# A two-layer graph network on one core: set-up and edge survey in one stage, and a third of the residual rows loaded on chip during layer 1

## The chip, the core and the metric

One core of a Trainium2 chip runs the whole program. The metric is the device time of one execution in microseconds (us). The engines are TensorE (PE in the profile; PEld is its weight load), VectorE (DVE), ScalarE (ACT), GpSimd (POOL) and SyncE (SP). SP, ACT and POOL issue transfers, and 16 DMA engines carry them out.

## What is computed

50000 nodes have 64 features each. 25000 drawn edges are taken in both directions and a self-loop is added for each node, so there are 100000 edges, sorted by destination. Two residual layers follow:

```python
edge_index = jnp.stack([src, dst])
h = relu(layernorm(x))
# layer 0: an MLP on the pair of rows of every edge, summed by the row's node
m = concat([h[src], h[dst]], -1)
m = softplus(m @ W0 + b0); m = softplus(m @ W1 + b1); m = m @ W2 + b2
x = x + segment_sum(m, src, N)
h = relu(layernorm(x))
# layer 1: neighbours summed, two dense layers, batch norm over all nodes
z = h + segment_sum(h[src], dst, N)
z = relu(z @ V1 + c1) @ V2 + c2
z = (z - mean(z, 0)) * rsqrt(var(z, 0) + 1e-5) * gamma + beta
out = x + h + relu(z)
```

## The kernel before

Nodes are handled in 49 blocks of 1024 (`BLOCKS`, `NB`), a block being 8 tiles of 128 rows. The program is a row of stages, each an `nc.Block` in which every engine has its own instruction list. At the end of a stage all engines meet; between engines within a stage only semaphores (`wait_ge`, `then_inc`) order the work.

- The set-up block `setup` (lines 184 to 292). SP issues 20 loads of weights and biases (L285) and then 4 loads into the diagonal blocks of `gw1_s` and `gw2_s` (L290). GpSimd makes `ident`, `earlier`, `pair_mean`, `iota_row` and other constants. VectorE derives `twice`, `slot_hot`, `iota_h`, `iota_two` and `half_mean`, waits for all 20 loads, and then computes an upper bound of the hidden values of layer 0 (`w0_up` to `bound_faults`, L232 to L252) in turns with TensorE and ScalarE.
- `survey()` loads the edge lists `src` and `dst` and a list `next_s` (`dst` shifted by one, with N at its end), each as 125 partitions of 800 (`SURVEY_P`, `COLS`). VectorE runs through about 60 instructions on them, nearly each of which waits for the one before (`link`). It finds for each edge its block, tile and place, and writes five fp16 fields per edge, which SP stores to the table `edge_fields` (L470). After that VectorE counts faults of the structure.
- `prepare()` normalises the nodes block by block and builds from `edge_fields` the tables that the layers gather by. It first makes `iota_tile`, `tile_base` and `tile_sub` on GpSimd (L546 to L550) and `iota_wide` on VectorE (L604); VectorE waits for all four before its first block.
- `edges0()` is layer 0. It also stores `r_t`, the rows x + h that the end of the kernel adds.
- `edges1()` is layer 1. For each block GpSimd issues 9 indirect gathers of 128 rows (L1226), SP loads the block's own rows (`self_rows`, L1213), TensorE sums them by one-hot matrices and applies the two dense layers, and VectorE checks marks and collects statistics. Gathered and own rows have a ring of 4 buffers (`RING`): GpSimd waits for `nodes_summed` of four blocks earlier. The result `z_t` stays on chip.
- `verdict()` sums the faults into `fast_ok`. If it is 1, `finish()` runs, otherwise `general_path()`, which the inputs here do not take.
- `finish()` combines the statistics and then goes through the blocks: ScalarE normalises (`normalise`, L1476), TensorE turns the block back to rows (`turn_back`, L1461), VectorE adds the residual rows (`add`, L1441) and ScalarE's queue stores them (`store`, L1488). SP loads the residual rows of `r_t`, 256 KB a block, four blocks ahead (L1412). `resid` and `outs` have a ring of 4, `y` and the banks two buffers. VectorE's `add` waits for `turned`, for `loaded` and for `stored` of the block four earlier.

The helper `rounds` writes a loop of four blocks per turn with registers; `unrolled` writes every block out.

## Time and profile before

| | us |
|---|---|
| median of 3 runs | 1774.12 |
| lowest and highest run | 1773.20, 1774.54 |
| the profiled execution | 1776.38 |
| its span, from first to last instruction | 1774.5 |

| engine | busy us | share of the span |
|---|---|---|
| TensorE, matmul | 1351.2 | 76% |
| TensorE, weight load | 990.3 | 56% |
| VectorE | 1073.8 | 61% |
| GpSimd | 993.0 | 56% |
| ScalarE | 949.0 | 53% |

The page divides the span into 40 slices of 44 us. Shares of busy time are averages over stages with different limits, so the stages are read one by one. Each row of a timeline gives start, duration, engine, line, operation and tile; in brackets stands how long the engine was idle before and what released it. `SPq` and `ACTq` are the queues of these engines, in which the issue of a transfer is an instruction. A window's row gives busy time and number of instructions of each engine in a stretch, then the clock granted to TensorE as a share of full speed, the mean busy share of the 16 DMA engines, and what they moved.

### The profile page before, as it was taken

What the parts mean: (1) busy time and instruction counts of PE and PEld (TensorE: products, weight loads), DVE (VectorE), ACT (ScalarE), POOL (GpSimd) and SP (SyncE); (2) the same over time, 40 slices, a digit from 0 to 9 for tenths busy, and PEclk for the clock granted to TensorE, in tenths of its full rate; (3) what the DMA queues carried; (4) which work ended last, traced back from release to release, by engine and by line L of the source; (5) the groups of instructions that cost most, each with busy time, mean ns of one, the idle gap of its engine ahead of it and who ended that gap; (6) DMA issues with size and microseconds to landing.
All of it is one profiled execution on the core that took longest, in us unless ns stands there. A gap on an engine that the chain in (4) does not pass through costs nothing. (4 is left out here: it accounts for less than half of the span.)

```text
span 1774.5 us, 38847 instructions
## 1 busy us (share of the span) xinstructions
PE 1351.2 (76%) x10949; PEld 990.3 (56%) x10949; DVE 1073.8 (61%) x3556; ACT 949.0 (53%) x2310; POOL 993.0 (56%) x1004
## 2 busy tenths in 40 slices
PE   0066649999999999999999997466676667776665
PEld 0055536777777777777777775344444444444344
DVE  4899965666666676666666766344444444444344
ACT  0099967777777777777777776012222221211244
POOL 1288846545545445455454451777777777777400
PEclk9999999999999999999999999678888887887855
DMA  1267744555455555554555544333333332322179
GB/s 37 55 151 169 163 108 127 127 133 146 120 145 136 130 145 125 134 145 121 145 135 130 146 121 92 81 62 63 63 62 62 62 62 60 62 58 62 21 263 317
DMA packets 435970, 201.68 MB, mean 114 GB/s; under 512 B 382585, under 2 KB 408710, under 8 KB 435866
## 3 DMA queue, kind: packets, MB, share of 16 engines
q1 hardware_dynamic: 343384, 142.00, 31.2%
q0 software_dynamic: 28224, 32.57, 9.7%
q10 hardware_dynamic: 64258, 25.65, 5.3%
q8 instruction: 73, 1.20, 0.3%
q14 instruction: 31, 0.25, 0.0%
HBM read 131.49 MB, written 55.79 MB: 106 GB/s over the span
## 5 line engine op out<-in xcount | busy, mean ns | idle before, releaser
L843 POOL DMA_INDIRECT fast_gathered<-h_table,fast_gather_i x441 | 419.8, 952 | 416.0 <-PE bank L1011 220.3
L1226 POOL DMA_INDIRECT fast_gathered<-h_neighbours_table,far_src x441 | 420.6, 954 | 167.9 <-issue 134.1
L1131 ACT ACTIVATE fast_h<-bank,b_s 128x384 f32<-128x384 f32 (+1 forms) x490 | 299.2, 621 | 150.4 <-PE bank L1038 113.1
L1287 PE MATMUL node_sums<-twice,fast_self_rows 128*64 128x128 f32 x784 | 122.4, 384 | 198.7 <-DMA fast_gathered<-h_neighbours_table,far_src 198.7
L1138 ACT ACTIVATE fast_h<-fast_h 128x384 f32<-128x384 f32 (+1 forms) x490 | 263.8, 558 | 0.0
L1047 PE MATMUL bank<-fast_h,w_s 128*128 128x384 f32 (+1 forms) x490 | 235.3, 562 | 28.0 <-ACT fast_h L1138 28.0
L1318 ACT ACTIVATE fast_z_in<-node_sums 128x512 f32<-128x512 f32 x49 | 29.3, 597 | 420.4 <-PE node_sums L1293 420.4
L1287 PEld LDWEIGHTS node_sums<-twice,fast_self_rows 128*64 128x64 f32 x784 | 105.0, 198 | 236.8 <-issue 231.0
L1293 PE MATMUL node_sums<-fast_hot,fast_gathered 128*64 128x256 f32 (+1 forms) x980 | 212.4, 440 | 0.0
L1272 DVE BATCH_NORM_STATS2 z_stats<-z_t (+1 forms) x48 | 33.3, 694 | 290.8 <-ACT z_t L1329 290.8
L1293 PEld LDWEIGHTS node_sums<-fast_hot,fast_gathered 128*64 128x64 f32 x980 | 139.4, 182 | 61.2 <-issue 36.4
L877 DVE TENSOR_TENSOR fast_message<-bank,b_s 128x192 f32<-128x192 f32 x147 | 52.6, 358 | 195.1 <-PE bank L1067 195.1
L1016 PE MATMUL bank<-fast_dst_hot,fast_own_rows 128*64 128x128 f32 x1568 | 160.7, 278 | 1.0 <-issue 1.0
L1011 PE MATMUL bank<-ident,fast_gathered 128*64 128x128 f32 x882 | 152.3, 282 | 0.0
L1067 PEld LDWEIGHTS bank<-w_s,fast_h 128*128 128x128 f32 x882 | 121.5, 191 | 49.5 <-ACT fast_h L1138 12.1
L1237 DVE TENSOR_SCALAR fast_hot<-iota_row,from_sub 128x256 f32<-128x256 f32 (+1 forms) x441 | 129.2, 366 | 16.9 <-PE node_sums L1293 12.3
L1016 PEld LDWEIGHTS bank<-fast_dst_hot,fast_own_rows 128*64 128x64 f32 x1568 | 125.3, 137 | 11.2 <-issue 2.7
L1047 PEld LDWEIGHTS bank<-fast_h,w_s 128*128 128x128 f32 x490 | 77.4, 189 | 83.2 <-ACT fast_h L1138 72.3
L1067 PE MATMUL bank<-w_s,fast_h 128*128 128x64 f32 x882 | 114.4, 266 | 0.5 <-ACT fast_h L1138 0.5
L908 DVE TENSOR_SCALAR fast_dst_hot<-fast_local,node_col 128x384 f32<-128x384 f32 x294 | 109.0, 412 | 7.4 <-DMA fast_local<-local_rows 7.4
L1011 PEld LDWEIGHTS bank<-ident,fast_gathered 128*64 128x64 f32 x882 | 96.8, 137 | 26.7 <-issue 26.7
L637 PE MATMUL bank<-prep_spread,prep_row_hot 128*128 128x27 f16 x833 | 60.1, 220 | 66.6 <-POOL prep_spread L558 51.2
(242 smaller groups left out, 2948.7 us busy)
## 6 DMA issues: line engine op xcount, KB each, us to landing
fast_local<-local_rows SPq DMA_DIRECT2D x49, 576.0 KB
h_neighbours_table<-fast_h_rows SPq DMA_DIRECT2D x49, 320.0 KB, 6.1
fast_self_rows<-h_neighbours_table SPq DMA_DIRECT2D x49, 320.0 KB, 3.1
h_table<-prep_normed ACTq DMA_DIRECT2D x49, 256.0 KB, 2.8
fast_own_rows<-h_table SPq DMA_DIRECT2D x49, 256.0 KB
fast_own_cols<-h_cols SPq DMA_DIRECT2D x49, 256.0 KB
x_plus_h<-fast_total SPq DMA_DIRECT2D x49, 256.0 KB, 6.6
finish_resid<-x_plus_h SPq DMA_DIRECT2D x49, 256.0 KB, 4.5
```

Of the source, the lines that this page charges most:

```text
L843: pool.indirect_dma_start(gathered[slot][:, j * D:(j + 1) * D], None, h0_t, bass.IndirectOffsetOnAxis(ap=gather_i[q][:, n:n + 1], axis=0))\
L908: last = V.tensor_scalar(dst_hot[q][:, (2 * n + w) * FW:(2 * n + w + 1) * FW], local[q][:, n * FW:(n + 1) * FW], node_col[:, w:w + 1], Non ...
L1011: last = M(to, gathered[q * GK + k][:, j * D:(j + 1) * D], ident[:, :], start=True, stop=True)
L1016: last = M(to, own_rows[q][:, sub * D:(sub + 1) * D], dst_hot[q][:, at:at + P], start=(sub == lo), stop=(sub == hi - 1))
L1047: M(ps_2[:, 0:w], w1_s[:, :], h1[at][:, 0:w], start=True, stop=True).then_inc(pre2_done, 1)
L1067: last = M(ps_raw[:, j * D:(j + 1) * D], h2[at][:, j * P:(j + 1) * P], w2_s[:, :], start=True, stop=True)
L1131: A(to[at][:, 0:w], psum[:, 0:w], ACT.Exp, bias=b_s[:, :]).then_inc(done, 1)
L1138: A(to[at][:, 0:w], to[at][:, 0:w], ACT.Ln, bias=1.0).then_inc(done, 1)
L1226: pool.indirect_dma_start(gathered[q][:, c * MW:(c + 1) * MW], None, h1_t, bass.IndirectOffsetOnAxis(ap=far_src[:, tile:tile + 1], axis=0))\
L1237: last = V.tensor_scalar(hot[q % 2][:, c * HW:c * HW + (hi - lo) * P], iota_row[:, (lo - c + 1) * P:(hi - c + 1) * P], from_sub[:, bass.ds ...
L1287: nc.tensor.matmul(banks[6 + q % 2][h * D:(h + 1) * D, k * P:(k + 1) * P], self_rows[q][:, at:at + D], twice[:, :], start=(k == 0), stop=F ...
L1293: last = nc.tensor.matmul(banks[6 + q % 2][h * D:(h + 1) * D, (a - h * HALF) * P:(z - h * HALF) * P], gathered[q][:, c * MW:c * MW + D], h ...
```

## The change

- The block `setup` is gone. Its work is part of `survey()`. The edge lists are the first loads on SP's queue. The weight loads are issued by ScalarE's queue. The VectorE part that needs the weights is cut into three (`bound_of_norm`, `bound_of_first`, `bound_of_second`) and put between steps of the survey. The bank numbers of its two matmuls change.
- The transfers of 125 partitions (`src`, `dst`, `edge_fields`) are each cut into 112 and 13 partitions, the one of `next_s` into 112, 12 and the last row. The last element of `next_s` is set by VectorE's memset ahead of the loads instead of by a transfer.
- `iota_wide`, `iota_tile`, `tile_base` and `tile_sub` are made on GpSimd in the survey, behind `edge` and `later`. `iota_h` is gone.
- In `edges1()` SP also loads the residual rows of blocks 1, 4, ..., 46 (16 blocks, `KEPT`) into a tile `kept` of 32 KB per partition. In `finish()` SP loads only the other 33 (`READ`), in a ring of 4 of their own, and `add` takes each block from where it is. SP's list in both stages and VectorE's in `finish()` are written out instead of looped.

The diff, cut to its core (the constants on GpSimd, the bound's instructions and the list of weights are the same lines as before, in a new place):

```diff
-        with ExitStack() as ph, nc.Block("setup") as block:
...
         def survey():
...
+                EVEN_P = P_ // 16 * 16
+                halves = ((0, EVEN_P), (EVEN_P, P_))
+                last_rows = P_ // 32 * 32
                 with nc.Block("survey") as block:
...
+                        def bound_of_norm():
+                            dve.wait_ge(s_w, 16 * 20)
+                            V.tensor_tensor(w0_own[:, :], w0_parts[0][:, :], w0_parts[1][:, :], ALU.add)
...
+                        def bound_of_first():
+                            dve.wait_ge(s_root, 2)
...
+                        def bound_of_second():
+                            dve.wait_ge(s_upper_ps, 2)
...
+                        V.memset(next_s[last_rows:P_, COLS - 1:COLS], N).then_inc(s_end, 1)
+                        V.memset(gw1_s[:, :], 0.0).then_inc(s_gz, 1)
+                        V.memset(gw2_s[:, :], 0.0).then_inc(s_gz, 1)
                         V.memset(none[:, :], 0.0)
                         V.memset(pad[:, :], -1.0)
                         V.memset(starts[:, BLOCKS:BLOCKS + 1], float(E + 2 * (ROWS - N)))
-                        dve.wait_ge(s_edges, 16 * 2)
+                        dve.wait_ge(s_ci, 1)
+                        V.tensor_scalar(twice[:, :], ident[:, :], 2.0, None, ALU.mult)
...
+                        dve.wait_ge(s_pm, 3)
...
+                        dve.wait_ge(s_edges, 16 * 4)
...
                         link(V.tensor_tensor(start_step[:, :], next_start[:, :], first_start[:, :], ALU.subtract))
+                        bound_of_norm()
...
                         floor_of(sub_of[:, :], local[:, :], P)
+                        bound_of_first()
...
                         V.tensor_scalar(fields[:, :, 4], local[:, :], 1.0, None, ALU.add)
+                        bound_of_second()
...
                     @block.gpsimd
                     def _(pool):
-                        nc.gpsimd.iota(end_of_all[:, :], [[0, 1]], base=N, channel_multiplier=0).then_inc(s_end, 1)
+                        nc.gpsimd.memset(ident[:, :], 0.0).then_inc(s_cz, 1)
...
                         nc.gpsimd.iota(edge[:, :], [[1, COLS]], base=0, channel_multiplier=COLS,
                                        allow_small_or_imprecise_dtypes=True).then_inc(s_const, 1)
                         nc.gpsimd.affine_select(out=later[:, :], in_=ones[:, :], compare_op=ALU.is_gt, fill=0.0,
                                                 base=0, pattern=[[1, 128]], channel_multiplier=-1).then_inc(s_later, 1)
+                        nc.gpsimd.iota(groups(iota_wide[:, :], EVEN), [[1, P], [0, EVEN]], base=0, channel_multiplier=0,
+                                       allow_small_or_imprecise_dtypes=True).then_inc(s_tables, 1)
+                        nc.gpsimd.iota(iota_tile[:, :], [[1, TILES_ALL]], base=0, channel_multiplier=0,
+                                       allow_small_or_imprecise_dtypes=True).then_inc(s_tables, 1)
...
+                    @block.scalar
+                    def _(act):
+                        act.preload_act_table_set(EXP_LN_SET)
...
+                        for to, fr in loads:
+                            act.dma_start(to, fr).then_inc(s_w, 16)
+                        act.wait_ge(s_gz, 2)
...
                     @block.sync
                     def _(sp):
-                        sp.dma_start(src_s[:, :], src.rearrange("(p j) -> p j", p=P_)).then_inc(s_edges, 16)
-                        sp.dma_start(dst_s[:, :], dst.rearrange("(p j) -> p j", p=P_)).then_inc(s_edges, 16)
-                        sp.dma_start(next_s[0:P_ - 1, :], dst[1:1 + (P_ - 1) * COLS].rearrange("(p j) -> p j", j=COLS))\
-                          .then_inc(s_next, 16)
+                        for to, values in ((src_s, src), (dst_s, dst)):
+                            for a, z in halves:
+                                sp.dma_start(to[a:z, :], values[a * COLS:z * COLS].rearrange("(p j) -> p j", j=COLS))\
+                                  .then_inc(s_edges, 16)
+                        sp.wait_ge(s_end, 1)
+                        for a, z in ((0, EVEN_P), (EVEN_P, P_ - 1)):
+                            sp.dma_start(next_s[a:z, :], dst[1 + a * COLS:1 + z * COLS].rearrange("(p j) -> p j", j=COLS))\
+                              .then_inc(s_next, 16)
...
-                        sp.wait_ge(s_end, 1)
-                        sp.dma_start(next_s[P_ - 1:P_, COLS - 1:COLS], end_of_all[:, :]).then_inc(s_next, 16)
                         sp.wait_ge(s_chain, at_step[PLACED])
-                        sp.dma_start(edge_fields[0:E, :].rearrange("(p j) k -> p (j k)", p=P_),
-                                     fields[:, :, :].rearrange("p j k -> p (j k)")).then_inc(s_out, 16)
+                        for a, z in halves:
+                            sp.dma_start(edge_fields[a * COLS:z * COLS, :].rearrange("(p j) k -> p (j k)", j=COLS),
+                                         fields[a:z, :, :].rearrange("p j k -> p (j k)")).then_inc(s_out, 16)
...
         def prepare(h0_cols):
...
-                        V.tensor_copy(groups(iota_wide[:, :], EVEN), iota_h[:, :].unsqueeze(2).to_broadcast([128, P, EVEN]))\
-                         .then_inc(wide_made, 1)
-                        dve.wait_ge(wide_made, 3)
-                        dve.wait_ge(const_made, 3)
+                        dve.wait_ge(wide_made, 2)
...
         def edges1():
...
-                        rounds(sp, [(0, load)], BLOCKS)
+
+                        def keep_residual(b, q, turn):
+                            if b in KEPT:
+                                sp.dma_start(kept_of(b), residual_rows(b)).then_inc(residuals_kept, 16)
+                        unrolled([(0, load), (1, keep_residual)], BLOCKS)
+                        sp.wait_ge(residuals_kept, 16 * len(KEPT))
...
         def finish():
...
-                        rounds(sp, [(0, load)], BLOCKS)
+                        for n, b in enumerate(READ):
+                            if n >= RING:
+                                sp.wait_ge(out_ready, READ[n - RING] + 1)
+                            sp.dma_start(quads(resid[n % RING][:, :]), residual_rows(b)).then_inc(loaded[n % RING], 16)
...
-                            dve.wait_ge(loaded[q], 16 * (turn + 1))
+                            if b in KEPT:
+                                residual = kept_of(b)
+                            else:
+                                n = READ.index(b)
+                                dve.wait_ge(loaded[n % RING], 16 * (n // RING + 1))
+                                residual = quads(resid[n % RING][:, :])
...
-                        rounds(dve, [(1, add)], BLOCKS)
+                        unrolled([(1, add)], BLOCKS)
...
+        KEPT = range(1, BLOCKS, 3)
+        READ = [b for b in range(BLOCKS) if b not in KEPT]
+        kept_rows = ExitStack()
+        kept = kept_rows.enter_context(nc.sbuf_tensor("kept", [128, len(KEPT) * BW], F32))
         edges1()
```

## Rows read from the trace of the kernel before

**Rows 1.** Timeline of the first 32 us: start, us, engine, line, what [idle before].

```profile
0.80 1.22 SPq L285 DMA_DIRECT2D w_swapped<-in_L_gnn_W  x2
...
1.50 0.98 POOL L197 IOTA iota_row<- 128x1024 f32 x1
...
4.91 0.22 DVE L230 TENSOR_SCALAR half_mean<-pair_mean 64x128 f32<-64x128 f32 x1
...
12.61 2.52 SPq L290 DMA_DIRECT2D gw_s<-in_L_gnn_W  x4
...
18.32 0.34 SPq L461 DMA_DIRECT2D survey_src_s<-in_src  x1
...
26.94 0.58 DVE L353 CAST survey_src_f<-survey_src_s 125x800 f32<-125x800 int32 x1 [7.55 <-DMA survey_dst_s<-in_dst]
...
31.65 0.99 DVE L358 TENSOR_TENSOR survey_own<-survey_src_f,survey_dst_f 125x800 f32<-125x800 f32 x1
```

**Rows 2.** Windows: length; PE, PEld, DVE, ACT, POOL busy; clock; DMA share; GB/s.

```profile
14.20:18.10 3.90, 1.17 (x4) 1.00 (x4) 1.76 (x11) 0.46 (x2) 0.00 (x0) 1.00 0.06 13
...
19.90:26.90 7.00, 0.00 (x0) 0.00 (x0) 0.00 (x0) 0.00 (x0) 0.00 (x0) 1.00 0.31 120
...
75.20:76.20 1.00, 0.00 (x0) 0.00 (x0) 0.00 (x0) 0.00 (x0) 0.00 (x0) 1.00 0.18 47
...
120.00:140.00 20.00, 12.98 (x126) 10.66 (x126) 20.00 (x32) 19.32 (x86) 17.79 (x13) 1.00 0.76 169
```

**Rows 3.** Timeline of the end of the survey and the start of prepare.

```profile
48.76 0.16 DVE L397 TENSOR_TENSOR survey_start_step<-survey_next_start,survey_first_start 125x1 f32<-125x1 f32 x1
...
66.75 0.29 SPq L470 DMA_DIRECT2D edge_fields<-survey_fields  x1
...
75.01 0.16 DVE L434 TENSOR_TENSOR structure_faults<-survey_fault_sum,survey_total_off 128x1 f32<-128x1 f32 x1
...
77.32 0.43 SPq L534 DMA_DIRECT2D prep_xin<-in_x  x1
...
77.42 1.64 DVE L604 COPY prep_iota_wide<-iota_h 128x2304 f16<-128x2304 f16 x1
...
77.80 2.51 POOL L548 IOTA prep_tile_base<- 128x441 f32 x1
...
80.25 1.51 POOL L550 IOTA prep_tile_sub<- 128x441 f32 x1
...
80.70 0.23 ACT L667 ACTIVATE prep_row_of<-prep_raw 128x17 f16<-128x17 f16 x1 [2.10 <-DMA prep_raw<-edge_fields]
...
81.86 0.69 DVE L591 TENSOR_REDUCE prep_mean<-prep_xin 128x8 f32<-128x512 f32 x1 [2.80 <-POOL prep_tile_sub L550]
```

**Rows 4.** Tile of the node rows, 70 to 100 us: issue to landing.

```profile
DMA to landing us min/median/max: 2.9/2.9/3.1
```

**Rows 5.** Layer 1's gathers: their line, what POOL waited for, the stage's window.

```profile
L1226 POOL DMA_INDIRECT fast_gathered<-h_neighbours_table,far_src x441: 940/944/1092, 1112.6 to 1666.4; - x147
...
  issue: 134.1, 440
...
1150.00:1640.00 490.00, 335.17 (x1723) 218.71 (x1723) 226.97 (x1290) 97.87 (x172) 371.25 (x390) 0.80 0.30 62
```

**Rows 6.** Timeline of finish: the additions of blocks 1, 3 and 48.

```profile
1698.23 0.69 DVE L1441 TENSOR_TENSOR finish_outs<-bank,finish_resid 128x512 f32<-128x512 f32 x1 [0.16 <-PE bank L1461]
...
1700.64 0.69 DVE L1441 TENSOR_TENSOR finish_outs<-bank,finish_resid 128x512 f32<-128x512 f32 x1 [0.55 <-PE bank L1461]
...
1767.01 0.69 DVE L1441 TENSOR_TENSOR finish_outs<-bank,finish_resid 128x512 f32<-128x512 f32 x1 [0.69 <-DMA out<-finish_outs]
```

**Rows 7.** Window of 10 us in the middle of finish.

```profile
1720.00:1730.00 10.00, 7.63 (x28) 5.09 (x28) 4.90 (x8) 5.00 (x7) 0.00 (x0) 0.50 1.04 345
```

**Rows 8.** Waits of 1695 to 1775 us: who, for whom; total, times, longest.

```profile
DVE finish_outs L1441 <- DMA out<-finish_outs: 31.2, 39, 1.7
```

**Rows 9.** Page, DMA issues: count, KB each, median us to landing.

```profile
finish_resid<-x_plus_h SPq DMA_DIRECT2D x49, 256.0 KB, 4.5
```

More of the change, by code:

```diff
@@ L307, in survey @@
                 (src_f, dst_f, next_f, own, own_upto, own_before, edge, rank, blk_of, next_blk, seam, tile_of, sub_of,
-                 local, place, far, work, none, high, row) = (whole(n) for n in (
+                 local, place, far, work, none) = (whole(n) for n in (
                      "src_f", "dst_f", "next_f", "own", "own_upto", "own_before", "edge", "rank", "blk_of", "next_blk",
-                     "seam", "tile_of", "sub_of", "local", "place", "far", "work", "none", "high", "row"))
+                     "seam", "tile_of", "sub_of", "local", "place", "far", "work", "none"))
+                high, row = none, rank
                 fields = ph.enter_context(nc.sbuf_tensor("survey_fields", [P_, COLS, FIELDS], F16))
@@ L446, in _ @@
                                          start=True, stop=True).then_inc(s_pe, 1)
+                        pe.wait_ge(s_up, 2)
+                        nc.tensor.matmul(banks[3][:, 0:1], w0_up2[:, :], ones[:, 0:1], start=True, stop=True)\
+                          .then_inc(s_upper_ps, 1)
+                        pe.wait_ge(s_up, 4)
+                        nc.tensor.matmul(banks[5][:, 0:1], w1_up[:, :], upper[:, 1:2], start=True, stop=True)\
+                          .then_inc(s_upper_ps, 1)
                         pe.wait_ge(s_chain, at_step[FAULTS])
@@ L485, in prepare @@
                 raw = t("raw", [128, RAW * FIELDS], RING, F16)
-                EVEN = RAW + RAW % 2
                 row_hot = t("row_hot", [128, P * EVEN], 2, F16)
-                iota_wide = t("iota_wide", [128, P * EVEN], 1, F16)[0]
                 row_of = t("row_of", [128, EVEN], 2, F16)
@@ L2110, in _ @@
                             act.wait_ge(stored[q], 16 * ((BLOCKS - q + RING - 1) // RING))
-        survey()
         with ExitStack() as both_phases:
             h0_cols = both_phases.enter_context(nc.sbuf_tensor("h0_cols", [128, BLOCKS * TW], F32))
-            prepare(h0_cols)
+            with ExitStack() as tables:
+                EVEN = RAW + RAW % 2
+                iota_wide = tables.enter_context(nc.sbuf_tensor("iota_wide", [128, P * EVEN], F16))
+                iota_tile = tables.enter_context(nc.sbuf_tensor("iota_tile", [128, TILES_ALL], F16))
+                tile_base = tables.enter_context(nc.sbuf_tensor("tile_base", [128, TILES_ALL], F32))
+                tile_sub = tables.enter_context(nc.sbuf_tensor("tile_sub", [128, TILES_ALL], F32))
+                survey()
+                prepare(h0_cols)
             edges0(h0_cols)
```

211 lines of the change are left out of this document (88 added, 123 removed).

## Prediction

> **What bounds the kernel now.** I read the page's engine shares first: no engine is full over the whole span, so the kernel is a row of stages with a different limit each. Every stage ends in a barrier of all engines, so time saved inside one moves all that follows and gains of different stages add. The page's chain covers only the last stage; the other stages I read from timelines and windows.
>
> In the head, the timeline shows the set-up of weights and constants up to 18 us with the edge lists not yet asked for: their first load is issued at 18.32, VectorE takes it up at 26.94 after 7.55 us of pure wait, and the survey's first real step begins at 31.65 [rows 1]. In the wait the window shows 0.31 of the DMA engines busy at 120 GB/s [rows 2]: about 5 of 16. From 31.65 VectorE runs a dependent chain to 75.17 [rows 3].
>
> In layer 1 (`edges1`) GpSimd issues 441 gathers from 1112.6 to 1666.4, one per 1.259 us; it waited for nothing but its own issue, 0.30 us each time [rows 5]. That stage is bound by issuing gathers; its DMA share is only 0.30 [rows 5].
>
> In `finish` the DMA engines are the bound: share 1.04, 345 GB/s [rows 7]. VectorE's addition waits 39 times, 31.2 us, for an output tile that is still being stored [rows 8].
>
> **Part 1, the edge lists first.** The loads of `src` and `dst` are issued where `w_swapped` was, from 0.80 [rows 1], and in two pieces, 112 and 13 partitions. I read the 5 busy engines of 16 as a consequence of 125 partitions, and expect 112 to use all 16. At 25 GB/s for an engine (120 over 0.31 of 16) [rows 2] 0.8 MB of two lists takes 2 us on 16 engines. Four issues at up to 0.61 us (two took 1.22) [rows 1] end at 3.2; a 256 KB load lands 2.9 us after issue [rows 4]; the third is the last large piece, issued by about 2.0 and larger, so I put both lists at 5.5. The three pieces of the shifted list follow and land at about 6.7. VectorE's own work ahead of the wait ends at 5.13 as before [rows 1], since GpSimd makes `ident` and `pair_mean` in the same order; the cleared tiles moved in front of it fit into its wait for them. Two casts of about 0.5 each from 5.5, the third at 6.75, 0.6 long: the first survey step begins at 7.35 instead of 31.65 [rows 1]. **Gain 24.3.** Bounds: 24.8 if the lists are there at 5.13, 21.3 if the weights, which use the same engines, take half of them all along: the three lists, 1.2 MB, need 3 us on 16 engines and would need 6.
>
> The 24 weight loads move from SP's queue to ScalarE's, which has nothing else queued there. On SP they were issued from 0.80 to 15.13 [rows 1]; if ScalarE starts even 1.5 later, to 16.7, landed by 19.6 at 2.9 a load [rows 4]. VectorE now waits for them in `bound_of_norm`, behind L397. That step ends at 48.92, 17.3 after 31.65 [rows 1, 3], so at 24.6 in the new count: 5 us of cover. Queued behind this wait is the whole rest of the survey, so without the cover every late microsecond would be lost. The two later waits (`bound_of_first`, `bound_of_second`) stand several full-width VectorE steps further on, and the whole bound chain with TensorE and ScalarE took 3.9 us [rows 2]; they wait for nothing.
>
> What the insertion adds to VectorE's chain is its own 11 instructions, 1.76 us of busy time [rows 2], with their gaps **1.9 lost**.
>
> The store of the fields is cut in the same way. Before, it was issued at 66.75, VectorE ended at 75.17, but the DMA engines ran on after 75.2 (0.18 of that microsecond, 47 GB/s) [rows 2, 3], to about 75.9. On 16 engines 1 MB moves in 2.5 us at 25 GB/s an engine and lands some 5 after issue (2.9 for a quarter of it [rows 4]), ahead of VectorE's 8.4 us of fault counts. **Gain 0.7** (0 to 0.8).
>
> **Part 2, the tables.** In `prepare` VectorE stood 2.80 us until GpSimd had made `tile_sub`, and began at 81.86, 4.54 after the stage's first load [rows 3]. With the tables made earlier it waits for that load alone: 77.32 plus 2.9 is 80.2 [rows 3, 4]. ScalarE's `prep_row_of` at 80.70 shows that the edge records are there before the first sum ends [rows 3]. VectorE is busy for 20.00 of 20 us in this stage afterwards [rows 2], so the lead is kept: **gain 1.6** (0.8 to 1.7).
>
> The tables now run on GpSimd during the survey, behind `edge` and `later`, which the survey needs, so no one waits for GpSimd's queue. Three of them are 4.5 us at most [rows 3]. `iota_wide` as an IOTA is not in the trace: by the flat `iota_row`, 0.98 for 1024 [rows 1], 2304 elements take 2.2 us; by `tile_sub`, 1.51 for 441 [rows 3], 7.9. Either ends before 20, with 30 us of cover. I charge nothing.
>
> **Part 3, the kept rows in layer 1.** 16 loads of 256 KB are added to SP's queue, which is idle between loads; the next `self_rows` load, issued blocks ahead, is all that queues behind one. Price on the path: none, as GpSimd needs `nodes_summed` of four blocks back and never waited for it. From the other side: 16 loads at 345 GB/s [rows 7] are 12 us if nothing hid them. A gain is excluded, since the gathers alone set the stage. I take 0, as it is the engine's own 0.30 that stands between all 440 gathers [rows 5]. The new wait at SP's end is for a load issued blocks earlier.
>
> **Part 4, finish.** Of 98 block transfers (49 in, 49 out) 16 go. From the addition of block 3 to that of block 48 it took 66.37 us, 1.475 a block [rows 6]. If transfers stay the bound: 1.475 x 82/98 = 1.234. The next limit is the dependent turn of ScalarE, TensorE and VectorE: before the output ring was full, blocks 1 to 3 came every 1.205 us, released by TensorE [rows 6]. Two limits 2% apart catch on each other; I take 1.27. Saved: 45 x 0.205 = **9.2** (bounds 12.2 at 1.205, 4.3 at 1.38, halfway back). The unrolled addition costs nothing that a row shows: VectorE has over half its time free [rows 7].
>
> **Sum.** 24.3 - 1.9 + 0.7 + 1.6 + 0 + 9.2 = 33.9. The profiled execution took 1776.4; it becomes 1742.5. It was 2.3 above the median of the runs, 1774.1, so I predict 1740.2.
>
> **Rivals.**
> *The split buys nothing.* If the pieces move no faster than the whole, the first step comes 31.65 - 18.32 = 13.3 after 0.80 [rows 1], at 14.1: 6.8 less, and the 0.7 goes too: 1747.7. Against it: 0.31 in use leaves room [rows 2]. The Trainium skill, "DMA: Bandwidth & Descriptors", section "Rules for kernel authors", advises against two transfers to disjoint partition halves, as they serialize on the same engines; by that rule this rival would come true. The 0.31 share speaks against it here, since the undivided transfer did not occupy the engines.
>
> *GpSimd's tables hold up VectorE.* Each would run beside the casts at the survey's start. Worst, a cast waits out all of `iota_wide`, 7.9 us: 1748.1. Against it: the COPY at 77.42 ran 1.64 us inside GpSimd's 2.51 us IOTA and did not wait for its end [rows 3]. The Trainium skill, "SBUF — State Buffer", section "SBUF: two separate sides", says that certain VectorE instructions and any GpSimd instruction take a shared pair of ports for their whole length, the other blocking. By that rule the loss is real; what the row shows is at most the IOTA being stretched, 2.51 against 1.51 for `tile_sub`.
>
> *Finish does not speed up*: the transfers taken away were not the ones waited for, as the additions wait for stores [rows 8]. Then 1.475 stays: 1749.4. Against it: share 1.04 means that loads and stores compete for one thing [rows 7].
>
> *Slower.* The kept loads stall GpSimd's gathers. A 256 KB load in crowded queues takes 4.5 us [rows 9]; if all 16 stopped the gathers for so long, 72 us are lost and the time is 1812. It decides from 33.9/16 = 2.1 us a load. Against it: the share is 0.30 there, and the gathers have blocks of lead.
>
> **Chances.** Forecast 0.72, finish unchanged 0.10, tables in the way 0.07, split useless 0.06, slower 0.03, a smaller mixture near nothing 0.02. A measurement of this kernel tells about 0.2% (3.5 us) from no change. Range: all bounds on the good side together give 24.8 - 1.9 + 0.8 + 1.7 + 12.2 = 37.6, 1736.5; on the bad side 21.3 - 1.9 + 0 + 0.8 + 4.3 = 24.5, 1749.6, which takes in the rivals of the split, the tables and finish. I take 1736 to 1749.5.
>
> **What would show it.** The survey's first product (`survey_own`) at 7 to 8 us, `survey_src_f` released by a DMA at about 5.5, a DMA share near 1 there; no idle time of VectorE ahead of `w_own`; `prepare`'s first load near 54 and its first sum 2.9 after it; gathers still 1.26 apart; additions in finish 1.27 apart, released by TensorE as often as by stores. It is wrong if casts stretch beside IOTA, if `w_own` waits for a load, or if finish stays at a share of 1 with additions 1.4 apart.

## The result, and the profile after

The changed kernel took 1751.49 us (median, 1748.86 to 1752.51); beside it the kernel before took 1774.33. The ratio is 0.9869 [0.9854, 0.9883], a gain of 22.8 us where 33.9 were forecast; 1751.49 lies 2 us above the range. The profiled execution took 1748.86 with a span of 1745.8.

The head first. Timeline of the changed kernel (start, us, engine, line, what [idle before and its releaser]):

```profile
4.46 0.80 POOL L417 IOTA survey_edge<- 125x800 f32 x1
4.54 0.80 DVE L283 TENSOR_SCALAR half_mean<-pair_mean 64x128 f32<-64x128 f32 x1 [0.62 <-POOL pair_mean L414]
...
5.47 4.29 POOL L421 IOTA iota_wide<- 128x2304 f16 x1
7.00 3.19 DVE L286 CAST survey_src_f<-survey_src_s 125x800 f32<-125x800 int32 x1 [1.41 <-DMA survey_dst_s<-in_dst]
9.71 0.89 POOL L423 IOTA iota_tile<- 128x441 f16 x1
10.12 0.92 DVE L287 CAST survey_dst_f<-survey_dst_s 125x800 f32<-125x800 int32 x1
10.56 1.71 POOL L425 IOTA tile_base<- 128x441 f32 x1
11.06 1.64 DVE L289 CAST survey_next_f<-survey_next_s 125x800 f32<-125x800 int32 x1
...
12.74 0.99 DVE L291 TENSOR_TENSOR survey_own<-survey_src_f,survey_dst_f 125x800 f32<-125x800 f32 x1
...
30.04 0.29 DVE L246 TENSOR_TENSOR w_own<-survey_w_part 128x128 f32<-128x128 f32 x1
...
57.74 0.16 DVE L370 TENSOR_TENSOR structure_faults<-survey_fault_sum,survey_total_off 128x1 f32<-128x1 f32 x1
58.61 0.42 SPq L534 DMA_DIRECT2D prep_xin<-in_x  x1
...
61.61 0.69 DVE L584 TENSOR_REDUCE prep_mean<-prep_xin 128x8 f32<-128x512 f32 x1 [2.83 <-DMA prep_xin<-in_x]
```

The lists land at 7.00, and the first cast then runs 3.19 us where it ran 0.58 before [rows 1]. (An IOTA is the instruction by which GpSimd writes the index tables here.) Each of the three casts ends 0.43 or 0.44 us after an IOTA of GpSimd ends (9.76, 10.60, 12.27). `survey_own` begins at 12.74, not at 7.35. `w_own` waits for nothing. `prepare`'s first sum begins at 61.61, against 81.86 [rows 3]: a lead of 20.25.

Windows of the changed kernel, two while the lists come, one in layer 1, two in `finish` (columns as in [rows 2]):

```profile
5.00:6.00 1.00, 0.00 (x0) 0.00 (x0) 0.58 (x2) 0.00 (x0) 1.00 (x3) 1.00 1.10 251
6.00:7.00 1.00, 0.00 (x0) 0.00 (x0) 0.00 (x0) 0.00 (x0) 1.00 (x1) 1.00 1.02 244
...
1130.00:1620.00 490.00, 339.09 (x1739) 221.76 (x1736) 228.38 (x1290) 97.87 (x172) 371.44 (x390) 0.80 0.33 69
...
1680.00:1690.00 10.00, 6.10 (x31) 4.41 (x29) 5.08 (x8) 5.99 (x8) 0.00 (x0) 0.84 1.04 340
...
1700.00:1710.00 10.00, 8.44 (x32) 5.74 (x32) 5.54 (x9) 6.50 (x8) 0.00 (x0) 0.50 1.01 328
```

The divided lists fill the DMA engines (1.02 to 1.10 against 0.31 [rows 2]). Layer 1 moves 69 GB/s instead of 62 [rows 5]. Its gathers, their line and what GpSimd waited for:

```profile
L1229 POOL DMA_INDIRECT fast_gathered<-h_neighbours_table,far_src x441: 940/944/1091, 1092.1 to 1645.8; - x147
...
  issue: 134.1, 440
```

They are 553.7/440 = 1.258 us apart, as before. In `finish`, the view of the tile `outs` (durations in ns min/median/max, first and last start; then VectorE's waits; then issue to landing of the stores):

```profile
L1448 DVE TENSOR_TENSOR finish_outs<-bank,finish_resid x33: 690/692/693, 1676.3 to 1738.2; 128x512 f32<-128x512 f32 x33
L1448 DVE TENSOR_TENSOR finish_outs<-bank,kept x16: 690/691/693, 1677.1 to 1736.0; 128x512 f32<-128x512 f32 x16
...
  DMA out<-finish_outs: 19.1, 27
  PE bank L1468: 11.5, 16
...
DMA to landing us min/median/max: 2.2/4.1/5.4
```

From the first addition to the last it is 61.9 us (69.6 before), 1.290 a block, and the wait for stores is still the largest: 19.1 us in 27 times, against 31.2 in 39 [rows 8]. A store is issued 0.94 us after its addition begins, in the timeline of the changed kernel

```profile
1705.18 0.69 DVE L1448 TENSOR_TENSOR finish_outs<-bank,kept 128x512 f32<-128x512 f32 x1 [0.65 <-DMA out<-finish_outs]
1706.12 0.38 ACTq L1495 DMA_DIRECT2D out<-finish_outs  x1
```

as in that of the kernel before (1722.20 and 1723.13). That kernel's view of `outs` has a landing of 4.7 us:

```profile
L1441 DVE TENSOR_TENSOR finish_outs<-bank,finish_resid x49: 690/692/694, 1697.4 to 1767.0; 128x512 f32<-128x512 f32 x49
...
DMA to landing us min/median/max: 3.4/4.7/5.7
```

### The profile page after: what moved, and what is told of

Read it like the earlier page. It is cut to its first block and busy times, and to the rows that moved or that the text cites. A ratio compares the mean times of both kernels' runs of the same rounds, so it can differ in the third digit from the quotient of the medians.

```text
span 1745.8 us, 38415 instructions
## 1 busy us (share of the span) xinstructions
PE 1352.4 (77%) x10949; PEld 993.5 (57%) x10949; DVE 1077.9 (62%) x3555; ACT 948.8 (54%) x2310; POOL 997.1 (57%) x1004
## 3 DMA queue, kind: packets, MB, share of 16 engines
q0 software_dynamic: 28224, 32.57, 10.1%
## 5 line engine op out<-in xcount | busy, mean ns | idle before, releaser
L1290 PE MATMUL node_sums<-twice,fast_self_rows 128*64 128x128 f32 x784 | 126.3, 393 | 195.8 <-DMA fast_gathered<-h_neighbours_table,far_src 179.3
L551 POOL TENSOR_TENSOR prep_spread<-prep_tile_hot,prep_raw 128x459 f16<-128x459 f16 x49 | 94.3, 1924 | 65.4 <-DVE prep_tile_hot L572 64.1
```

Source lines behind the costliest of these rows:

```text
L1290: nc.tensor.matmul(banks[6 + q % 2][h * D:(h + 1) * D, k * P:(k + 1) * P], self_rows[q][:, at:at + D], twice[:, :], start=(k == 0), stop=F ...
```

## The experiments

The kernel before ran beside every group; its median went from 1774.3 to 1777.2, so kernels of different groups are compared by their ratios. "Additions" is the time from the first to the last addition of `finish` in the profiled execution.

### GpSimd's tables beside the casts

GpSimd makes the tables later, when VectorE's long two-input instructions run:

```diff
+                        pool.wait_ge(s_chain, at_step[OFFSET])
                         nc.gpsimd.iota(groups(iota_wide[:, :], EVEN), ...
...
+                        pool.wait_ge(s_chain, at_step[STEP])
                         nc.gpsimd.iota(tile_base[:, :], ...
```

> The changed kernel, but GpSimd starts iota_wide and iota_tile only when VectorE begins own_before, and tile_base and tile_sub only behind the first work step after bound_of_norm, stretches in which VectorE runs instructions of 0.98 to 1.05 us with two inputs. Theory A (GpSimd's tables hold VectorE's casts): the first cast goes back from 3.19 to about 0.58 us, the second and third from 0.92 and 1.64 to 0.58, survey_own begins at about 8.7 instead of 12.74, the time falls by about 4.0 us. Rival B (the casts were long because the edge lists' and the weights' transfers fill the same memory, DMA share 1.0 up to 8 us): the casts stay as long, survey_own stays near 12.7, the time stays within 1 us. Rival C (the tables only move their cost): survey_own at 8.7, but the instructions around own_before stretch by up to 4 us, time unchanged.

1748.02 us, 0.9852 [0.9837, 0.9867]. Its timeline:

```profile
7.10 0.58 DVE L287 CAST survey_src_f<-survey_src_s 125x800 f32<-125x800 int32 x1 [1.50 <-DMA survey_dst_s<-in_dst]
7.59 0.57 DVE L288 CAST survey_dst_f<-survey_dst_s 125x800 f32<-125x800 int32 x1
9.17 0.58 DVE L290 CAST survey_next_f<-survey_next_s 125x800 f32<-125x800 int32 x1 [1.01 <-DMA survey_next_s<-in_dst]
9.78 0.99 DVE L292 TENSOR_TENSOR survey_own<-survey_src_f,survey_dst_f 125x800 f32<-125x800 f32 x1
...
17.72 1.05 DVE L301 SCALAR_TENSOR_TENSOR survey_own_before<-survey_own_upto,survey_offset,survey_own 125x800 f32<-125x800 f32 x1
17.76 4.29 POOL L423 IOTA iota_wide<- 128x2304 f16 x1 [12.24 <-DVE survey_offset L300]
18.81 0.99 DVE L304 TENSOR_TENSOR survey_rank<-survey_edge,survey_own_before 125x800 f32<-125x800 f32 x1
```

The casts take 0.58 again, with the same transfers in flight, and `survey_own` comes 2.96 us earlier (not 4.0, since the shifted list is there only at 9.17). The same IOTA of 4.29 us costs two-input instructions nothing (1.05, 0.99). So the tables held up the casts, by 3.0 us in the trace; the ratios differ by as much (0.9869 - 0.9852, of 1774), but their intervals overlap. The Trainium skill, "SBUF — State Buffer", section "SBUF: two separate sides", describes such a lock: a GpSimd instruction holds the shared ports for its whole length against VectorE's two-port modes, and against two-input instructions only if it reads SBUF (the memory on chip) itself. The rows agree for an IOTA, which reads nothing there: 3.19 against 0.58 for the cast, 1.05 and 0.99 for the others.

Then the weights as well: ScalarE waits for the lists before it issues them.

```diff
+                        act.wait_ge(s_edges, 16 * 4)
                         for to, fr in loads:
                             act.dma_start(to, fr).then_inc(s_w, 16)
```

> As the kernel with late tables, and ScalarE issues the 24 weight loads only when both edge lists have landed. Theory A (the weights' small packets share the DMA engines and hold up the lists, 1.41 us of wait ahead of the first cast): the lists land at about 5.5 instead of 7.0, survey_own begins at about 7.3, 1.4 us earlier than with late tables alone; the last of the 20 loads lands near 21, ahead of bound_of_norm near 24.5, so nothing is lost there; the time is about 1.4 lower. Rival B (the lists' own volume sets their landing): the lists land at 6.5 to 7.0, gain under 0.5 us. Rival C (the weights are now late): w_own waits for its loads and the survey gives back what it won.

1747.2 us, 0.9841 [0.9827, 0.9854]; against the run before it the intervals overlap, so the gain in time is not resolved. The profile resolves it:

```profile
6.59 0.58 DVE L287 CAST survey_src_f<-survey_src_s 125x800 f32<-125x800 int32 x1 [1.00 <-DMA survey_dst_s<-in_dst]
...
8.60 0.99 DVE L292 TENSOR_TENSOR survey_own<-survey_src_f,survey_dst_f 125x800 f32<-125x800 f32 x1
...
57.43 0.69 DVE L588 TENSOR_REDUCE prep_mean<-prep_xin 128x8 f32<-128x512 f32 x1 [2.75 <-DMA prep_xin<-in_x]
```

`survey_own` begins at 8.60 instead of 9.78 (7.3 was expected), and the first sum of `prepare` at 57.43, a lead of 24.4. In total that is the head that the prediction summed, though not in its parts.

### The two halves apart

First the new head with `edges1()` and `finish()` as before, then the old head with the kept rows; the kernel before and the changed kernel again stood beside one of the later groups.

```diff
-        KEPT = range(1, BLOCKS, 3)
...
+                        rounds(sp, [(0, load)], BLOCKS)
...
-                        unrolled([(1, add)], BLOCKS)
+                        rounds(dve, [(1, add)], BLOCKS)
```

> The changed kernel's survey and tables, with layer 1 and finish as in the kernel before (no kept rows, both loops looped). Theory A (the parts add, and the kept rows bring 7.7 us in the span): the span is 1774.5 - 21 = 1753.5, and the last addition comes 69.6 us after the first. What is open is the time outside the span, 1.9 us in the profiled execution of before and 3.1 to 5.2 in the four of the changed kernel: if the new head causes it, this kernel's runs are 3 to 5 us above their span, 1757; if the kept rows or the unrolled lists of finish cause it, they are 1.9 above it, 1755.4.

1756.76 us, 0.9897 [0.9882, 0.9912]; additions 70.2.

```diff
+        with ExitStack() as ph, nc.Block("setup") as block:
...
-                        bound_of_norm()
...
-                        nc.gpsimd.iota(groups(iota_wide[:, :], EVEN), ...
```

> The kernel before with the kept rows, the 33 reads and the unrolled additions alone; its head is unchanged. Theory A (parts add): the last addition comes 61.9 us after the first instead of 69.6, the span is 1766.8. The time outside the span: 1.9 us (1768.7) if the new head causes the larger one, 3 to 5 us (1770 to 1772) if the kept rows or the unrolled lists do. Rival: the gathers of layer 1 are slower than one per 1.259 us in some of the runs, which the one profiled execution of the changed kernel did not show; then spans scatter by 2 us here as in the changed kernel.

1767.91 us, 0.9963 [0.9950, 0.9977]; additions 61.0. So the head alone is worth 1.03% (18.3 us), the kept rows alone 0.37% (6.6 us) and on top of the head 0.28% (5.0 us); the halves add up within their intervals.

> The kernel before, unchanged. Asked: the scatter of its span and of the time outside the span, 1.9 us in the one profiled execution so far, against 3.1 to 5.2 in executions of kernels with the new head and 3.2 with the kept rows alone. If the change adds to the time outside the span, this one stays at 1.9; if that time scatters in every kernel, it is 3 to 5 here too and then the 1774.5 us span of the first profile was a long one, as its time of 1776.4 was (median 1774.3).

> The changed kernel again, beside its variants on the same chip. Expected 1751.5 against 1774.3, ratio 0.987; first cast again held up beside the tables, survey_own at 12.7.

They gave 0.9998 [0.9989, 1.0007] with additions of 69.3, and 0.9863 [0.9848, 0.9878] with additions of 64.0. Two executions of one kernel can thus differ by 2 us in this view (61.9 and 64.0). A looped `finish` differs by more: 69.3 to 70.2 in three executions, but 66.3 in the kernel before with divided lists (below), whose `finish` is not touched:

```profile
L1446 DVE TENSOR_TENSOR finish_outs<-bank,finish_resid x49: 691/692/693, 1689.5 to 1755.8; 128x512 f32<-128x512 f32 x49
```

So a difference of 3 us between two single executions tells nothing.

### What sets the pace of finish

```diff
-        KEPT = range(1, BLOCKS, 3)
+        KEPT = range(1, 2)
```

> The changed kernel with one kept block (block 1) instead of 16; the lists of SP and VectorE are written out as in the changed kernel. Theory A (finish gains by the transfers taken out of it): the last addition comes about 69.5 us after the first, as with no kept rows (69.6 and 70.2), the time is about 1757. Rival (the written-out lists bring the gain, since registers and loop turns go): it stays near 62, the time near 1751.5.

1755.47 us, 0.9887 [0.9871, 0.9902]; additions 66.3, between the two expectations. The lists are written out here and 97 blocks move instead of 98. Whether writing them out brings anything is not shown: a looped `finish` took 66.3 too, and 0.9887 is not clear of the 0.9897 of the head alone. The other 15 kept blocks bring 3 to 4 us by the ratios of the changed kernel (0.9869 and 0.9863) and 2 to 4 in additions, neither resolved by itself.

Then eight output tiles instead of four, with late tables and weights, and ScalarE's list written out because of the longer ring:

```diff
-                resid, outs = t("resid", [P, BW]), t("outs", [P, BW])
+                OUTS = 8
+                resid, outs = t("resid", [P, BW]), t("outs", [P, BW], OUTS)
...
-                        rounds(act, [(0, normalise), (2, store)], BLOCKS)
+                        unrolled([(0, normalise), (2, store)], BLOCKS)
```

> The kernel with late tables and late weights, and in finish a ring of 8 output tiles instead of 4, with ScalarE's list written out (needed for a ring of 8). It asks what holds the additions 1.30 us apart. Theory A (the DMA engines' throughput, 428 KB a block): the wait for output tiles shrinks or moves to the loads, the last addition still comes 60 to 62 us after the first. Rival B (the latency of a store through a ring of 4 while the engines are not full all the time): additions every 1.20 to 1.24 us, 58 to 59.5 us, 2 to 3 us gained, and the additions are released by TensorE.

1739.68 us, 0.9799 [0.9786, 0.9812]. The view of `outs`, then in a second fence two windows of `finish`:

```profile
L1453 DVE TENSOR_TENSOR finish_outs<-bank,finish_resid x33: 691/692/693, 1671.8 to 1724.5; 128x512 f32<-128x512 f32 x33
...
  PE bank L1473: 11.7, 21
  DMA finish_resid<-x_plus_h: 5.7, 9
  DMA out<-finish_outs: 4.2, 9
...
DMA to landing us min/median/max: 3.5/6.9/8.5
```

```profile
1680.00:1690.00 10.00, 6.28 (x34) 4.77 (x35) 5.91 (x9) 6.59 (x9) 0.00 (x0) 1.00 1.07 362
...
1700.00:1710.00 10.00, 6.73 (x37) 5.18 (x38) 6.28 (x10) 7.40 (x11) 0.00 (x0) 1.00 1.09 384
```

Additions take 52.7 us, 1.098 a block, faster than both limits of the prediction (1.234 and 1.205). Stores land later than with four tiles (6.9 us against 4.1), yet VectorE waits 4.2 us for them instead of 19. (A store is issued 0.72 us after its addition begins here, as at 1699.88 and 1700.60. A tile is back after 0.72 + 6.9 = 7.62 us, 0.95 a block, under the pace.) The DMA engines move 384 GB/s at a share of 1.09, so 345 GB/s at 1.04 [rows 7] was not their limit.

> The kernel of the run with late tables and late weight loads (1747.2, additions of the last stage first to last 61.3 us), with one edit: ScalarE's list of the last stage is written out instead of looped; the output ring stays at four. The run with eight output tiles had both edits and took 52.7 us, 1739.7. Theory A (the ring of four is the limit, since an output tile is reused only after its store has landed, some 4 us later): nothing changes, 61 us and 1747 to 1748, and VectorE's wait for stores stays near 19 us. Theory B (the loop of ScalarE's list, with its register and branch instructions, set the pace): the 8.6 us come here without the ring, about 53 us and 1739. A half each: about 57 and 1743.

Its edit is the last two lines of the diff above alone, on the kernel with late tables and weights. 1746.98 us, 0.9834 [0.9821, 0.9848]; additions 62.6, VectorE's wait for stores 26.1 us. ScalarE's loop was not the limit; the ring was. It is worth 9.9 us of additions, and 6.2 us by the ratios (0.9834 - 0.9799): the span ends 9.6 us after the last addition begins with eight tiles (1734.1 and 1724.5), 7.6 with four (1742.3 and 1734.7), and that takes 2 us back.

TensorE's granted clock is a rival, as it was 0.50 for most of `finish` in the changed kernel and 1.00 for most of it with eight tiles. Windows over all additions: the changed kernel, the kept rows alone, eight tiles, and the end of eight tiles:

```profile
1676.00:1738.00 62.00, 49.25 (x194) 34.56 (x192) 33.19 (x48) 38.13 (x47) 0.00 (x0) 0.56 0.98 319
...
1695.00:1756.00 61.00, 44.54 (x194) 31.60 (x192) 33.21 (x48) 38.15 (x47) 0.00 (x0) 0.72 0.98 323
...
1672.00:1725.00 53.00, 38.30 (x192) 28.17 (x190) 33.15 (x49) 37.20 (x47) 0.00 (x0) 0.89 1.04 359
...
1718.00:1725.00 7.00, 5.69 (x23) 3.70 (x21) 4.31 (x7) 3.95 (x5) 0.00 (x0) 0.50 1.09 383
```

A mean clock of 0.72 instead of 0.56 goes with 61.0 us instead of 61.9, no more than the scatter, and at 0.50 the last six additions with eight tiles, from 1718.69 to 1724.46, are 1.15 apart. So the clock is not what brings the 9.9 us.

```diff
-        KEPT = range(1, BLOCKS, 3)
+        KEPT = range(1, 2)
```

> The kernel with eight output tiles (1739.7, 52.7 us for the additions of the last stage), with one block of residual rows loaded ahead instead of sixteen, so that the last stage moves 97 blocks of 256 KB instead of 82. Theory A (transfers are the bound at the 378 GB/s seen with eight tiles): 96 x 256 KB at 378 GB/s is 66 us for the stage, against 56 for 82, so the additions take 9 to 10 us more, about 62, and the time 1749. Theory B (with eight tiles the turn of the engines is the bound at 1.10 a block, and the transfers fit under it): 53 to 55 us and 1740 to 1742; the kept rows would then be worth nothing beside a longer ring.

That is the same edit on the kernel with eight tiles. 1751.64 us, 0.9856 [0.9841, 0.9871]; view of `outs` and window:

```profile
L1453 DVE TENSOR_TENSOR finish_outs<-bank,finish_resid x48: 691/692/693, 1673.0 to 1739.4; 128x512 f32<-128x512 f32 x48
...
  DMA finish_resid<-x_plus_h: 31.3, 42
  PE bank L1473: 3.9, 6
```

```profile
1700.00:1710.00 10.00, 8.17 (x31) 5.28 (x29) 5.54 (x8) 6.43 (x8) 0.00 (x0) 0.50 1.09 381
```

Additions 66.4, 1.383 a block. Two transfers of 256 KB in 1.383 us are 379 GB/s, which is the window's figure: now the transfers are the bound, and VectorE waits for loads. Theory A had the cause right, and the price by the ratios (10.1 us, 0.9856 - 0.9799, where 9 to 10 were expected); the additions grew by 13.7. With one kept block eight tiles gain nothing over four (66.4 and 66.3, so four tiles reach the same rate there); with 16 kept, they gain 9 to 10 us of additions. Kept rows and a longer ring are worth most together.

### What the division is worth

```diff
-                halves = ((0, EVEN_P), (EVEN_P, P_))
+                halves = ((0, P_),)
...
-                        for a, z in ((0, EVEN_P), (EVEN_P, P_ - 1)):
+                        for a, z in ((0, P_ - 1),):
```

> The kernel with late tables and late weight loads (1747.2; first survey product at 8.60), with the lists and the store of the fields undivided, 125 partitions in one transfer. Theory A (the division into 112 and 13 is what fills the 16 DMA engines): the DMA share is near 0.3 while the lists come, the first product begins at about 14.1, as 13.3 us lay between the issue of the lists and it before, and the store of the fields ends after VectorE, 0.7 later: 1753 to 1754. Theory B (the division buys nothing, the early issue alone does): first product at 8.6, time 1747.

1757.7 us, 0.9890 [0.9874, 0.9905], against 0.9841 divided: 8.7 us. Timeline, then windows (lists, and the fields' store):

```profile
9.59 0.58 DVE L287 CAST survey_src_f<-survey_src_s 125x800 f32<-125x800 int32 x1 [3.98 <-DMA survey_dst_s<-in_dst]
...
14.36 0.58 DVE L290 CAST survey_next_f<-survey_next_s 125x800 f32<-125x800 int32 x1 [3.70 <-DMA survey_next_s<-in_dst]
14.97 0.99 DVE L292 TENSOR_TENSOR survey_own<-survey_src_f,survey_dst_f 125x800 f32<-125x800 f32 x1
```

```profile
6.00:7.00 1.00, 0.00 (x0) 0.00 (x0) 0.00 (x0) 0.00 (x0) 0.00 (x0) 1.00 0.32 131
...
59.00:60.00 1.00, 0.43 (x2) 0.34 (x2) 0.40 (x4) 0.00 (x0) 0.00 (x0) 1.00 0.35 144
```

The first product begins 6.4 us later (14.97 against 8.60), and since the store still runs when VectorE is done, the first sum of `prepare` 7.9 (65.30 against 57.43). The same division put into the kernel before, alone:

> The kernel before, with the lists and the store of the fields divided into 112 and 13 partitions and nothing else. Theory A (the divided transfers cause the time outside the span): near 5 outside. Theory B: near 2.3. The span gains what the division is worth in the old place: the lists come 18.32 to about 23 instead of 26.9 and the shifted list about 1.5 later, so the first product stands at 24.7 to 25.5 instead of 31.65, and with 0.7 of the store the span is 7 us shorter: 1768 to 1770.

1767.38 us, 0.9954 [0.9940, 0.9967], which is 8.2 us, with `survey_own` at 25.89 instead of 31.65 [rows 1]. The Trainium skill, "DMA: Bandwidth & Descriptors", section "Rules for kernel authors", advises against two transfers to disjoint partition halves, since both spread over the same 16 engines, and recommends one transfer of 128 partitions. Undivided, 125 partitions used 0.32 of the engines, and here the measurement decides for the cut. The same page of the Trainium skill, section "Why a DMA increments its semaphore by 16 and not by 1", states what fits the rows: a transfer is spread over the largest number of engines up to 16 that divides the slowest dimension of both its sides, here the partitions. That makes 5 for 125 and 16 for 112.

### The time outside the span

Each execution has some time outside its span. For the kernel before it is 2.2 us (median over its runs, 1.8 to 2.7); for the changed kernel 3.1 to 5.2. The experiments with the old head have 3.0 (kept rows) and 2.0 (divided lists), all the others so far medians of 4.7 to 5.2. Which part of the new head costs it? Weights back on SP's queue, behind the lists; ahead of them; lists held until GpSimd's first constants; a small stage in front; all on the kernel with eight tiles:

```diff
-                        for to, fr in loads:
-                            act.dma_start(to, fr).then_inc(s_w, 16)
...
+                        for to, fr in loads:
+                            sp.dma_start(to, fr).then_inc(s_w, 16)
```

> The kernel with eight output tiles (1739.7, of which 5.1 us lie outside the span), with the 24 weight loads back on SP's queue, behind the three lists, instead of on ScalarE's. Theory A (what lies outside the span grew from about 2.5 to 5 us because ScalarE's queue is now used from the start of the program): outside the span 2 to 3 us, and the time near 1737. Theory B (it comes from something else in the new head): 5 us as before, and the time 1739 to 1740. In both, the step that needs the weights finds them there: the last of 24 issues at up to 0.61 us each ends by about 19, the step stands at 25 to 26.

> The kernel with eight output tiles and the weights on SP's queue (1742.4 beside a before of 1777.2; 5.1 us outside the span), with the 24 weight loads issued ahead of the lists instead of behind them. Theory A (large list transfers as the program's first transfers cost the 2.6 us outside the span): outside the span near 2.3. Theory B (something else of the new head): near 5. In both the lists are issued some 14 us later, from about 15 as before's four last weight loads ended at 15.1, so the first survey product stands at about 22.5 instead of 9.0 and the span is some 13 us longer.

```diff
+                        sp.wait_ge(s_ci, 1)
                         for to, values in ((src_s, src), (dst_s, dst)):
```

> The same kernel, with SP waiting for GpSimd's first constants (about 2.9 us) before it issues anything. Theory A (any transfer of the lists within the first 3 us costs time outside the span): near 2.3 outside, the span 2.1 longer, the time unchanged. Theory B: near 5 outside, the span and the time 2.1 longer.

```diff
+        with nc.Block("setup") as block:
+            @block.gpsimd
+            def _(pool):
+                nc.gpsimd.memset(ident[:, :], 0.0).then_inc(s_cz, 1)
...
+                nc.gpsimd.memset(ones[:, :], 1.0).then_inc(s_cz, 1)
```

> The same kernel, with the five memsets of GpSimd in a stage of their own ahead of the survey, so that all engines meet once more near the start and no transfer is issued before that. Theory A (that the first stage is now a long one, without an early meeting of the engines, costs the time outside the span): near 2.3 outside. Theory B: near 5. The span is about 2 us longer in both, for the memsets end at about 1.4 and a change of stage took 2.15 us before prepare.

Then the small stage behind the survey instead, and the changed kernel with the small stage in front:

```diff
                 survey()
+                with nc.Block("junk") as block:
+                    @block.gpsimd
+                    def _(pool):
+                        nc.gpsimd.iota(junk_row[:, :], ...
                 prepare(h0_cols)
```

> The kernel with eight output tiles and weights on SP's queue (outside the span 5.1), with one small stage (a single IOTA of one element per partition) between survey and prepare, instead of in front as in the run before (2.35 outside). Theory A (an early meeting of the engines is what counts): about 5 outside, as in the kernel without any small stage. Theory B (the number of stages, or where the later code comes to lie, counts): 2.1 to 2.5. The span grows by about 1 to 2 us in both.

> The changed kernel with GpSimd's five memsets in a small stage of their own in front, nothing else. Theory A (as with eight output tiles): outside the span 2.1 to 2.5 instead of 4 to 5, the span 0 to 1 us longer, the time 1749 to 1750.5 beside a before of 1775, a ratio near 0.985. Theory B: outside stays near 4.5 and the time at 1752.

| kernel | stages run | outside the span, median | time | ratio |
|---|---|---|---|---|
| eight tiles, weights on SP behind the lists | 6 | 5.1 | 1742.44 | 0.9803 [0.9789, 0.9816] |
| weights ahead of the lists | 6 | 5.2 | 1753.96 | 0.9880 [0.9864, 0.9895] |
| lists held | 6 | 5.2 | 1742.48 | 0.9815 [0.9799, 0.9830] |
| small stage in front | 7 | 2.33 | 1737.47 | 0.9790 [0.9775, 0.9805] |
| small stage behind the survey | 7 | 2.40 | 1739.2 | 0.9790 [0.9774, 0.9807] |
| changed kernel, small stage in front | 7 | 2.55 | 1750.44 | 0.9856 [0.9840, 0.9872] |

Neither the first transfers, nor their queue, nor an early meeting of the engines matter. With a stage more, in either place, the time outside is back at 2.3 to 2.6; the kernel before ran seven stages too, and the change left six. Why six cost more than seven (their number, or where later code comes to lie) the runs do not tell, and it stays open. The two with eight tiles and the small stage have the lowest ratio of all, 0.9790, but it is not clear of the 0.9803 of the same kernel without the stage, nor is 0.9856 clear of the changed kernel's 0.9869 and 0.9863: the gain in time is not resolved.

## Why the prediction missed

| term of the sum | predicted | measured |
|---|---|---|
| head, up to the first sum of prepare | 24.7 | 20.25 |
| kept loads in layer 1 | 0 | 0 |
| finish | 9.2 | 5.0 (0.9897 - 0.9869) |
| time outside the span | no term | -2.7 (4.9 for the new heads, 2.2 before) |
| sum | 33.9 | 22.55; the medians give 22.8 |

The head is read from the trace and `finish` from ratios of the time, so that the sum nearly closes is no proof of each term. The time lies 2 us above the range, and three shortfalls are each large enough for that: the tables (3.0), `finish` (9.2 - 5.0 = 4.2) and the time outside the span (2.7).

**The step that failed first is in Part 2: "I charge nothing" for the tables on GpSimd.** The covering stretch was counted (30 us until `prepare`), but not who runs beside them: the IOTAs held up VectorE's casts, which have one input. That cost 3.0 us. Its rival stood in the prediction with a chance of 0.07, and the row against it was misread. The COPY at 77.42 lasted 1.64 "inside" an IOTA of 2.51 [rows 3]. But a recorded duration includes standing still, as the cast of 3.19 us shows. `tile_base` takes 1.51 us in the run with late tables; the 1.0 more fits the same lock, held by VectorE this time, which no run tests. The row was no evidence against the rival. The 4.29 us of `iota_wide` lay within the bounds of 2.2 and 7.9.

**Part 1, lists at 5.5**: 7.00. The 25 GB/s of an engine, read from 5 busy engines [rows 2], does not hold for 16: at a share of 1.02 to 1.10 they moved 244 to 251 GB/s, some 15 each. And the weights took part of them, as one bound had priced: without these the casts begin at 6.59, the one of the shifted list at 7.99 instead of 9.17. What the late lists cost, the end of the stage gave back: its change took 0.87 us (57.74 to 58.61) where it took 2.31 (75.01 to 77.32 [rows 3]), a gain of 1.4 and not 0.7. So with tables and weights out of the way the head leads by 24.4, against 24.7. The other marks held: share near 1, `w_own` without a wait. The division is worth 6.4 + 1.5 = 7.9 where 7.5 were priced, the undivided store holding the stage 1.5 and not 0.7. The first sum of `prepare` begins 3.0 after its first load, as Part 2 had it (2.9).

**Part 3** held: 1.258 us between gathers.

**Part 4, 1.27 a block**: the size came out at 1.29, but from another cause, and in time the term was 5.0 (6.0 by the second run of the changed kernel), near its lower bound of 4.3. Neither limit named (transfers at 1.234, the turn at 1.205) was the next one. It is the ring of four: from an addition to the issue of its store 0.94 us, 4.1 more to the landing, so a tile comes back after 5.04, which is 1.26 a block. Before, it was (0.94 + 4.7)/4 = 1.41 of 1.45 measured. The rival with 0.10 had named the right wait, the stores. The turn of 1.205 is no limit either, as eight tiles run at 1.098; the transfers show as the bound with eight tiles and one kept block, at 1.383. What the lists written out bring, which I priced at nothing, is not shown.

**The sum** was made on the span and taken over to the time; that the difference of the two could change was in no rival.

## What to carry to other kernels

Before work is moved to an idle engine, look at which instructions of the other engines will run beside it, not only at whether it ends in time; a long duration in a row may be standing still, so compare with the same instruction elsewhere. Where a ring waits for stores, divide the turn of one buffer (work, issue, landing) by the ring's length and set it against the rate of the transfers: the larger one is the bound, and only a change to that one pays. Read the time outside the span for both kernels before taking a gain of the span for a gain of time.

## What the runs showed of the hardware

- An IOTA, which reads nothing from memory on chip, stretches a cast from 0.58 to 3.19 us and `half_mean` from 0.22 [rows 1] to 0.80, but not the two-input instructions beside it (1.05 and 0.99).
- A DMA share just above 1 is no full load: 345 GB/s at 1.04 [rows 7], 384 at 1.09 with eight tiles. And the same share is not the same rate: the lists moved 244 GB/s at 1.02.
- In `finish` of the changed kernel the granted clock fell within 1680 to 1690, TensorE busy for 6.10 of the 10 us, and was 0.50 (1.2 GHz) at 1700; with eight tiles TensorE was busy for 6.28, and the clock was 1.00 (2.4 GHz) there and at 1700, and 0.50 from 1718 on. [rows 7] show 0.50 in the kernel before. With four tiles a mean clock of 0.72 instead of 0.56 went with 0.9 us less of additions. Why the clock stays up longer with eight tiles is open.
- The program with six stages spends 3.1 to 5.6 us outside its span (medians 4.0 to 5.2), with seven 1.8 to 3.2 (medians 2.0 to 3.0); the cause is open.
